# Writing the first bf16 part of queries and keys on ScalarE, in a new merge of the work

**Profiler page.** How to read it: one execution, slowest core, us unless ns; L and a number is a source line. 1 busy time by engine, 2 the same in 40 slices (tenths; PEclk the granted TensorE clock), 3 DMA queues, 4 the chain that set the end, 5 groups by cost and what they waited for, 6 DMA issues and landing times.

```text
span 707.0 us, 11107 instructions
## 1 busy us (share of the span) xinstructions
PE 649.9 (92%) x4152; PEld 388.0 (55%) x4152; DVE 484.5 (69%) x1047; ACT 306.9 (43%) x443; POOL 185.7 (26%) x335
## 2 busy tenths in 40 slices
PE   6899897898999999999999999999999978997897
PEld 3457473344455467466565455765563434674575
DVE  1986658749888668788467975894595197833842
ACT  2432310671473553633635852335516746356142
POOL 4025420230035424411204222432104402241110
PEclk8999997998999999999999999999999989999899
DMA  7300182127220000280240000205610200000002
GB/s 215 85 0 1 35 226 69 35 66 197 68 68 2 0 1 3 63 197 8 71 128 1 2 1 0 67 2 133 179 52 2 66 2 2 3 2 0 2 2 66
DMA packets 30588, 37.52 MB, mean 53 GB/s; under 512 B 5223, under 2 KB 30003, under 8 KB 30408
## 3 DMA queue, kind: packets, MB, share of 16 engines
q1 hardware_dynamic: 29989, 36.46, 20.1%
q10 hardware_dynamic: 547, 0.37, 0.2%
HBM read 20.48 MB, written 16.34 MB: 52 GB/s over the span
## 4 chain that ended last, share of the span: by engine, by line
PE 63%; DVE 19%; ACT 9%; issue 3%; POOL 2%; DMA 1%; SPq 0%; ACTq 0%; POOLq 0%; DVEq 0%
PE acc L771 13%; PE ps L682 10%; PE ps L702 6%; PE ps L738 5%; DVE m L1236 5%; PE ps L758 5%; PE ps L715 4%; PE ps L706 3%; PE ps L719 2%; PE ps L779 2%; PE ps L693 2%; DVE m L1232 2%; PE ps L755 2%; PE ps L730 2%; PE ps L756 2%
## 5 line engine op out<-in xcount | busy, mean ns | idle before, releaser
L1434 POOL TENSOR_SCALAR_AFFINE_SELECT pt<-pt 125x500 f32<-125x500 f32 (+1 forms) x144 | 76.0, 530 | 349.2 <-ACT pt L973 268.5
L973 ACT ACTIVATE pt<-ps 125x750 f32<-125x750 f32 (+4 forms) x168 | 104.7, 656 | 116.6 <-PE ps L756 66.8
L738 PE MATMUL ps<-ks,qs 96*128 96x500 bf16 (+3 forms) x384 | 90.9, 325 | 11.3 <-DVE m L1236 6.2
L682 PE MATMUL ps<-cv,W 128*128 128x375 f32 x288 | 93.5, 480 | 3.1 <-DVE cv L1160 1.9
L1232 DVE TENSOR_REDUCE m<-ps 125x1 f32<-125x625 f32 (+1 forms) x96 | 79.0, 863 | 9.1 <-PE ps L740 8.4
L758 PE MATMUL ps<-qs,ks 98*128 98x250 bf16 (+3 forms) x384 | 76.2, 306 | 6.8 <-DVE m L1236 1.7
L1236 DVE TENSOR_REDUCE m<-ps 125x4 f32<-125x500 f32 (+2 forms) x72 | 70.1, 1017 | 9.6 <-PE ps L740 9.4
L977 ACT ACTIVATE pt<-ps 125x1000 f32<-125x1000 f32 (+1 forms) x72 | 59.5, 863 | 37.6 <-PE ps L758 36.7
L682 PEld LDWEIGHTS ps<-cv,W 128*128 128x128 f32 x288 | 53.6, 189 | 38.7 <-ACT xe L926 1.8
L771 PE MATMUL acc<-pt,vaug 125*32 125x250 f32 (+3 forms) x960 | 66.7, 393 | 3.9 <-POOL pt L1434 3.8
L771 PE MATMUL acc<-pt,v 125*65 125x250 f32 (+3 forms) x240 | 65.3, 388 | 2.3 <-POOL pt L1434 2.1
(11 more groups left out here) (191 smaller groups left out, 1056.4 us busy)
## 6 DMA issues: line engine op xcount, KB each, us to landing
stackd<-parts SPq DMA_DIRECT2D x16, 281.2 KB, 3.8
qs<-stackd SPq DMA_DIRECT2D x8, 562.5 KB, 4.9
ks<-stackd SPq DMA_DIRECT2D x8, 562.5 KB, 6.5
stackd<-parts SPq DMA_DIRECT2D x8, 421.9 KB, 3.5
stackd<-parts SPq DMA_DIRECT2D x16, 140.6 KB, 3.8
qs<-stackd SPq DMA_DIRECT2D x8, 281.2 KB, 3.6
ks<-stackd SPq DMA_DIRECT2D x8, 281.2 KB, 5.0
xin<-x_dram SPq DMA_DIRECT2D x3, 504.0 KB
```

The lines of the kernel that those rows point to most:

```text
L682: mm = nc.tensor.matmul(d[0:m, C1 + s:C1 + s + HALF], w[k], src[k][:, s:s + HALF], start=(k == 0), stop=(k == n - 1))
L738: nc.tensor.matmul(d[0:WL, c + s:c + e], qs[0:STACK, SLOT[g], h + k, P * i:P * i + WL], ks[0:STACK, SLOT[g], h + k, s:e], start=True, stop ...
L973: ins = nc.scalar.activation(pt[:, i % 2, h, a0:T], ring(b, key)[0:P, c:c + T - a0], ACT.Exp, scale=HD ** -0.5 if st == "F" else DH ** -0.5)
L1434: nc.gpsimd.affine_select(out=diag, in_=diag, compare_op=ALU.is_ge, fill=0.0, base=0, pattern=[[0, diag.shape[1]], [1, P]], channel_multip ...
```

**Old kernel.**

| | before |
|---|---|
| time, median of 3 | 707.86 us (707.82 to 708.55) |
| the profiled execution | 708.98 us, span 707.0 us |
| granted TensorE clock, mean | 0.972 |
| TensorE busy | 649.9 us (92%), 4152 matmuls |
| VectorE busy | 484.5 us (69%), 1047 instructions |
| ScalarE busy | 306.9 us (43%), 443 instructions |
| GpSimd busy | 185.7 us (26%) |

**Reference program.**

```python
xe = x @ W_in.T                                     # 384 features
h  = silu(depthwise_conv4(xe) + conv_b)
y  = (silu(h @ W_x.T) * silu(h @ W_z.T)) @ W_out.T
h  = gamma * (y - mean) / (std + 1e-6) + beta       # token mixer, "M"

n  = layernorm(h)                                   # causal attention, 12 heads of 16, "A"
q, k, v = split(n @ w_attn.T + b_attn)
h  = h + softmax(causal(q @ k.T / 4)) @ v @ w_proj.T + b_proj

n  = layernorm(h)                                   # three gated experts, heads of 64, "F"
h  = h + (experts(n) * top2_gate(n)) @ Wp + bp
```

**Modification.** ScalarE reads each projection from PSUM twice: once into `f` (float32), as before, and once into the first bf16 part. VectorE's cast, step 0 of the split, is gone, so the split counts three steps. The wait for the store that last read the `parts` buffer goes from VectorE to ScalarE, ahead of both passes. The semaphore that gives back the PSUM banks now follows the second pass. ORDER is a new string.

```diff
-        m += [("M", "qk", n)] + [("M", "sp", n, k) for k in range(4)] + [("M", "pw", n)]
+        m += [("M", "qk", n)] + [("M", "sp", n, k) for k in range(1, 4)] + [("M", "pw", n)]
...
 ORDER = merged("""
-m19 n5 m2 n m4 n6 m n6 m3 n6 m n m4 n m14 n2 m7 n2 m8 n m7 b m3 n m4 n m3 n9 s14 t s4 t e s e s e s e s e2 s e s
...
+m19 n6 m6 n6 m2 n10 m2 n2 m n m3 n m19 n3 m3 n2 m12 n2 m2 n m6 n11 m n4 m s2 n s n b s11 t s5 t e s e4 n s2 e s e
...
-        split = paired("split", 4 * NQ)
+        split = paired("split", 3 * NQ)
...
-                        sp.wait_ge(*split.at(b, 4 * (n + 1)))
+                        sp.wait_ge(*split.at(b, 3 * (n + 1)))
...
                         if n >= 2:
-                            act.wait_ge(*split.at(b, 4 * (n - 1)))
+                            act.wait_ge(*split.at(b, 3 * (n - 1)))
+                            act.wait_ge(*stack_w[n - 2].at(b, 96))
...
-                        ins = nc.scalar.activation(f[r][:, n % 2, :], row(b, key), ACT.Identity, bias=Bq[:, n, 0:1])
+                        nc.scalar.activation(f[r][:, n % 2, :], row(b, key), ACT.Identity, bias=Bq[:, n, 0:1])
+                        ins = nc.scalar.activation(parts[r][:, n % 2, 0, :], row(b, key), ACT.Identity,
+                                                   bias=Bq[:, n, 0:1])
...
-                        if k == 0:
+                        if k == 1:
                             dve.wait_ge(*emptied_at(b, ("M", "qk", n)))
-                            if n >= 2:
-                                dve.wait_ge(*stack_w[n - 2].at(b, 96))
-                            nc.vector.tensor_copy(part[:, 0, :], whole).then_inc(split.of(b), 1)
+                            if n:
+                                dve.wait_ge(*split.at(b, 3 * n))
+                            nc.vector.tensor_tensor(rest, whole, part[:, 0, :], ALU.subtract).then_inc(split.of(b), 1)
                         else:
-                            dve.wait_ge(*split.at(b, 4 * n + k))
-                            if k == 1:
-                                nc.vector.tensor_tensor(rest, whole, part[:, 0, :], ALU.subtract).then_inc(split.of(b), 1)
-                            elif k == 2:
+                            dve.wait_ge(*split.at(b, 3 * n + k - 1))
+                            if k == 2:
```

More of the change, by code:

```diff
@@ L226 @@
 ORDER = merged("""
-m19 n5 m2 n m4 n6 m n6 m3 n6 m n m4 n m14 n2 m7 n2 m8 n m7 b m3 n m4 n m3 n9 s14 t s4 t e s e s e s e s e2 s e s
[L228 to L241, removed]
+m19 n6 m6 n6 m2 n10 m2 n2 m n m3 n m19 n3 m3 n2 m12 n2 m2 n m6 n11 m n4 m s2 n s b s11 t s5 t e s e4 n s2 e s e
@@ new lines @@
+s e s3 n v e s n e n2 v e t2 e v e n2 v e v e3 v n v e5 v e2 v e2 n m v n2 e v e n5 l m2 n4 m2 s8 v s6 m t s2 t
+s3 v e s e s e s2 e s e s n2 e3 v s2 v n e2 s v e2 t v e v e t m5 n v2 e2 m3 n e2 m2 v n e2 v e v m4 n m3 v2 s2
+v e b m s3 v e2 m s v e2 f9 m2 f3 s2 f2 s f3 m2 f2 s2 f3 m f s2 f8 m2 s m f3 s3 m t2 s2 m s m2 f m8 v s2 e s v e
+s3 v2 e3 m2 v m e m2 e4 m3 v e2 v m t s3 e2 s m f v e s v e t m2 f2 t f3 l t v2 m4 e m4 e v2 s e m s2 v2 e s2 e
+v e s m3 s2 v e s3 v e s2 t v2 e s2 v2 e2 t2 s2 v e s v s v m t e2 m v s2 v e v e m s v e m s2 v e v e s e2 s e
@@ new lines @@
+v s e s e2 v s e v e2 o n v e2 t o v2 e t e o3 v2 e v m2 e2 m o v s3 v s e v s2 m v f e s v f2 e b f s2 v f5 e2
+n e n f s f2 s2 f3 n f3 s2 f3 n2 e f3 v e2 n5 f n f3 n v2 e t n e f6 v2 n2 t n e3 v e n3 e4 v s2 n e2 s3 n2 v e2
+s n2 v e s t f v s e l s3 n f s n f5 n s2 n5 v2 n t e s6 n s3 n7 s v2 e2 n4 t s2 n v e v e s2 v e t3 n3 v e s v
+e n s2 n v2 e s n3 v e v e v e t2 v n2 e n2 v n7 e v2 e v e v e v e v e2 n e n v n v e5 n2 v e2 n o2 n v o e2 v
+e s3 v e n s4 v2 n s2 n s2 n s3 o2 t v s2 v2 s t o e s2 e v f2 e2 v f2 e2 s e s e s3 v s3 v e s e v t e2 v e v e
@@ L242 @@
+v t e v e2 v e5 v e2 v e f5 e v e b v e f9 l s2 f2 s4 v f3 s5 f s3 f2 v t f8 t e2 f2 s3 e s e3 f v f e2 v e2 s v
+e2 s v e s v f2 e s4 v2 s v t s3 t f v2 t s v f2 v e2 f3 v2 t f2 e v e s v e v e s v2 e2 t v2 e v e f t f4 v e v
+e f5 v e v e f2 v2 f e v e v e v e f13 s6 f t2 f s8 v2 f s2 e2 v t s v f e v e f2 v e o s v t e v e f v e o t2 f
+v2 e v e v e v e v e v o e v2 e v e v e v e v2 o v o8
 """)
```

**After the run.** Run time went up by 1.5%.

| | before | after |
|---|---|---|
| median of 6 | 708.0 us | 720.31 us (717.96 to 722.52) |
| ratio, 95% interval | | 1.0154 (1.0125 to 1.0183) |
| profiled execution's span | 707.0 us | 718.9 us |
| granted TensorE clock, mean | 0.972 | 0.972 |

The kernel became 12.3 us slower; 706.0 us was forecast, with a range up to 711.0. The ratio is estimated from the runs; its interval holds the quotient of the two medians, 1.0174. The clock in the table is that of the one profiled execution. Over the six runs of the changed kernel it was 0.966 to 0.974, mean 0.969; over 17 later runs of the kernel before, 0.968 to 0.980, mean 0.975.

What follows compares the result with a forecast made beforehand. TensorE was taken to bound the kernel as a whole, busy 649.9 of 707.0 us. The terms summed as 707.9 - 1.7 - 1.0 + 0.8 = 706.0 us, range 701.0 to 711.0.

Steps and rivals of the forecast that it cites:

- Refitting should keep the gain and hide most ScalarE passes: Whole kernel, new merge: the removed casts' savings stay and most added ScalarE passes are hidden; 707.9 - 1.7 - 1.0 + 0.8 = 706.0 us.
- the gain: Casts leaving VectorE: 1.7 us in batch 0's opening, and some tenths each in three later batches among dense score work.
- the pass would cost nothing net in an unchanged order: On the chain, order unchanged: removing casts gives about 1.8 us, adding ScalarE passes takes about 2.2 us, nothing net.
- the opening: Batch 0's splits, VectorE the limit: ScalarE's store wait at the third split was expected to fall into idle time.
- the case for a slower kernel: Banks held 0.9 us more, ScalarE's store wait before exponentials, new order's cost elsewhere: 711.5 us; slower by over 0.2%, chance 0.31.
- VectorE's 6.6 us of casts: All splits: twelve casts of 0.552 us leave VectorE, 6.6 us of its work.
- ScalarE's addition: All splits: twelve more ScalarE passes like the present one of 0.886 us, 10.6 us.
- The 1.7 us from the casts out of the opening: Opening, where VectorE is the limit: three casts of batch 0 leave it, saving 1.7 us.
- The strongest way to the other side: Longer-held banks, ScalarE's store wait before exponentials, new order costing elsewhere: some 0.3 us per split, 3.6 us, giving 711.5 us.

**Why the prediction was wrong.**

**Main cause.** The new merge costs the time. With the cast put back on VectorE and only the order of the work new, the kernel took 720.92 us against 708.72, as much as the whole change (720.31 against 708.0). In the new order fewer or shorter units stand between a unit and what it needs. TensorE waits a microsecond more in places that have nothing to do with the split, such as 1.59 us in place of 0.57 ahead of the experts' first transpose, and 1.12 us for a product with the values that had not waited. Between 346 and 386 us the changed kernel lost 3.3 us, 1.6 us idle and 1.7 us by a stretch at 1.2 GHz. That stretch is not the order's alone: the kernel with the new order and the cast on VectorE waited the same 1.59 us at this place and kept the higher clock.

In the whole trace, outside the first 16 us, TensorE is idle 5.9 us more than before (57.0 in place of 51.1), and the clock takes up to 4.3 us more (41.0 us at the lower level in place of 32.4); 1.7 us remain that neither explains. The new order up to 320 us alone cost 4.3 us, from there on 10.5 us. In the trace of the first of these two kernels most of the loss came later, where its order was the old one and the clock was low. So the order is shown as the cause of the 12 us; how they are shared out between waits and the clock is read from single traces, and why the clock falls more often stays open.

**"Refitting should keep the gain and hide most ScalarE passes" was the step that failed.** The second half came true: in the changed kernel ScalarE never stood at the store's wait, and the traces with and without the pass in the new order end 0.8 us apart, the pass ahead. The gain was not kept: the new order alone, with the casts where they had been, already cost 12.2 us. A merge was counted as if it only moved what the change touches. It moved hundreds of turns, and its price elsewhere was left to the tail of the range, at 3.6 us. It was 12.

**That the pass would cost nothing net in an unchanged order was wrong too.** The forecast priced a removal and an addition by each engine's average share of the chain that ended last. In the old order the pass alone took 721.53 us against 708.72. At the third projection of batch 2, ScalarE waited 4.43 us for the store that reads the buffer it was to write, TensorE stood idle 4.13 us behind it for its PSUM banks, and about six us were gone. With a buffer of its own for that part, and the wait back on VectorE, the kernel took 715.2 us. The forecast priced this wait only in the opening, where the pass in the old merge lost 0.6 us by 157 us; in front of score exponentials it stood only in the case for a slower kernel, at 0.3 us a split. In batch 2 it cost twenty times that at one split. The other 6.6 us of this kernel's cost are not explained by it.

The Trainium skill, in "PSUM — Partial Sum Buffer", section "Engine vs sequencer instructions", says that the queues of ScalarE, VectorE and GpSimd are strict FIFO. The trace agrees: the exponential that began at 304.61 us began at 309.33 us when a wait that it did not need was put ahead of it on ScalarE.

**Sizes.** VectorE's 6.6 us of casts are right: its busy time fell by 6.4 us in the old merge (484.5 to 478.1). ScalarE's addition was put at 10.6 us and measured 8.6 (306.9 to 315.5), since neighbouring instructions overlap: the second of two passes starts 0.78 us after the first (93.05 and 93.83), though each lasts 0.88. For the same reason the way from the start of the pass into `f` to the first subtraction grew by 0.18 us, from 1.51 to 1.69 where nothing else waits, and not by 0.33. The 1.7 us from the casts out of the opening can't be seen: the changed kernel was 3.6 us behind at 157 us and even at 295 us. The kernel with the same order and the casts on VectorE fell 1.4 us further behind than it between 64 and 295 us, but it also had 6.8 us more at the lower clock there, which is up to 3.4 us.

**"The strongest way to the other side"** was that ScalarE stands at the store's wait in front of exponentials and that the new order pays elsewhere. The first is what happened in the old order, and not in the changed kernel. The second is what happened. Its 711.5 us were too small by 9 us: it counted 0.3 us for each split, and most of the cost lay between the splits.

**What to carry to other kernels.**

A new merge of the work can cost time by itself, in places that the change of instructions doesn't touch, and this price must stand in the sum as a term of its own: here it was 12 us on 708, more than anything that the change of instructions could save. Test the two halves of such a change apart before judging either. And when a write moves to another engine, its wait for the buffer's last reader moves with it: ask in every batch, not only the first, what stands behind that wait in the new engine's queue.

**What the runs showed of the hardware.**

In the changed kernel, an idle stretch of TensorE of 1.6 us at 380 us was followed by 3.4 us at 1.2 GHz, where the kernel before had 0.57 us and no fall. Transposes took 0.41 us in place of 0.28 there. Two kernels with the same order at this place and the cast on VectorE, one with the whole new order and one with it from 320 us on, waited 1.59 and 1.60 us and had no fall: their transposes took 0.27 us. So the same wait ahead of the same work brought a fall in one kernel and none in another.

The kernel with the new merge only up to 320 us lost 1.6 us at 343 to 345 us and 3.6 us between 525 and 590 us, in an order that was the old one. At 341 to 347 us 35 matmuls took 5.88 us busy in place of 4.25, at a granted clock of 0.72 in place of 1.00. The clock took 6.9 us between 581 and 598 us, where the kernel before lost 1.2 (580 to 593.5 us). A difference early in a run can so go with a low clock hundreds of microseconds later, in work whose order did not change. Averaged over seven runs this kernel's granted clock was 0.966, over the ten of the kernel before beside it 0.975.
